# A third place per key block for the second mixture's routing steps

## What was changed

Another `count` and another `route` are yielded in every key block, behind the weighted sums (`apply`). The steps themselves are the same ones and as many; a block now takes up to three of them and not two, until they are all done. In the last unit there is no routing and the items do nothing.

```diff
                                 for jb in range(8):
                                     yield "count", b, jb
                                     yield "route", b, jb
                                     if jb < 7:
                                         yield "score", b, jb + 1
                                     yield "count", b, jb
                                     yield "route", b, jb
                                     yield "apply", b, jb
+                                    yield "count", b, jb
+                                    yield "route", b, jb
                                     if not route and jb:
                                         for ch in range(3 * jb - 3, 3 * jb):
                                             yield "row", b, ch
                                     if b < last and jb == 3:
                                         yield "base", b + 1, 0
                                     if b < last and jb in (4, 5):
                                         yield "turned", b + 1, jb - 4
```

## The computation

```python
def gated_unit(x):                      # x: 4 x 1024 x 128
    uv = silu(xn @ uv_w.T)              # u: 256, v: 256, base: 128
    base = rope(base[:, :, None, :] * gamma + beta)
    q, k = base[:, :, 0], base[:, :, 1]
    qk = einsum('bis,bjs->bij', q, k) + w_rel[idx]
    kernel = square(relu(qk / sqrt_s))
    out = (u * einsum('bij,bje->bie', kernel, v)) @ o_w.T
    return x * res_scale + out

def mixture(xf):                        # 4096 x 128
    topw, topi = top_k(softmax(xf @ router_w.T), 2)
    topw = topw / (topw.sum(-1, keepdims=True) + 1e-6)
    order = lexsort((-fw, fe))          # by expert, then by weight
    rank = arange(N * K) - starts[se]
    keep = rank < capacity              # 640 for each expert
    ...
    eo = (silu(disp @ wg) * (disp @ wu)) @ wd
    return zeros.at[st].add(eo[se, pos] * (sw * keep))
```

## The kernel as it stood

| what | value |
|---|---|
| time, median of 3 runs | 4235.03 us (4231.71 to 4238.08) |
| profiled execution, its time | 4240.92 us |
| span of its profile | 4239.0 us |
| TensorE busy | 3327.3 us (78%) |
| VectorE busy | 2755.6 us (65%) |
| ScalarE busy | 2530.8 us (60%) |
| GpSimd busy | 1358.6 us (32%) |

### One profiled run, no edit

One profiled execution on the slowest core, in us unless ns is written; L12 is line 12 of the kernel. 1 busy time (PEld: TensorE's weight loads), 2 busy tenths in 40 slices (PEclk: granted clock), 3 DMA queues, 4 the chain that ended last, 5 costly groups with the idle time before them and its releaser, 6 DMA issues. The chain is left out here.

```text
span 4239.0 us, 53746 instructions
## 1 busy us (share of the span) xinstructions
PE 3327.3 (78%) x20124; PEld 1499.6 (35%) x20188; DVE 2755.6 (65%) x4534; ACT 2530.8 (60%) x4165; POOL 1358.6 (32%) x1266
## 2 busy tenths in 40 slices
PE   7995988989868889889898888888797987821127
PEld 4672221222222222222222566456563464311115
DVE  5225988989556666565565676477656324488886
ACT  2221776767768989989997777377643422322225
POOL 0501572010011010010000787188621505138880
PEclk9996999999979999999998999899988999865558
DMA  4111221010021010000000111011120122730000
GB/s 139 37 41 44 48 51 31 17 31 17 2 68 27 1 30 16 16 23 8 16 1 14 25 37 34 19 27 34 33 71 14 38 65 47 92 41 0 10 8 23
DMA packets 140793, 137.36 MB, mean 32 GB/s; under 512 B 42568, under 2 KB 105844, under 8 KB 140532
## 3 DMA queue, kind: packets, MB, share of 16 engines
q1 hardware_dynamic: 130996, 116.08, 12.5%
q0 software_dynamic: 8192, 16.79, 1.7%
q10 hardware_dynamic: 1344, 1.05, 0.1%
HBM read 64.12 MB, written 33.82 MB: 23 GB/s over the span
## 5 line engine op out<-in xcount | busy, mean ns | idle before, releaser
L476 PE MATMUL PS<-t 50*128 50x512 bf16 (+2 forms) x3072 | 743.2, 400 | 190.7 <-ACT t L629 47.3
L609 ACT ACTIVATE t<-PS 128x512 f32<-128x512 f32 x1024 | 532.6, 603 | 236.3 <-PE PS L476 235.5
L748 DVE TENSOR_TENSOR t<-t 128x1536 f32<-128x1536 f32 (+1 forms) x384 | 587.3, 1595 | 121.5 <-ACT t L629 71.3
L664 DVE TENSOR_REDUCE t<-PS 128x1 f32<-128x1024 f32 x512 | 600.9, 1215 | 50.4 <-PE PS L468 46.1
L550 PE MATMUL PS<-t 128*9 128x512 f32 x4096 | 552.0, 612 | 14.6 <-DVE t L748 14.0
L631 ACT ACTIVATE t<-PS 128x1536 f32<-128x1536 f32 (+1 forms) x384 | 477.9, 1311 | 57.1 <-PE PS L476 45.2
L476 PEld LDWEIGHTS PS<-t 50*128 50x128 bf16 (+2 forms) x3072 | 159.1, 94 | 977.6 <-ACT t L629 269.5
L629 ACT ACTIVATE t<-PS 128x1536 f32<-128x1536 f32 (+1 forms) x384 | 477.0, 1311 | 36.9 <-PE PS L476 25.8
L468 PE MATMUL PS<-t 48*128 48x512 bf16 x1024 | 342.7, 405 | 45.5 <-DVE t L664 24.8
L1845 POOL TENSOR_TENSOR t<-t 128x512 f32<-128x512 f32 x128 | 159.7, 1269 | 581.3 <-ACT t L1710 580.8
L2665 PE MATMUL PS<-t 128*128 128x32 f32 x256 | 61.1, 403 | 344.2 <-ACT t L2711 280.9
(11 more groups left out here) (406 smaller groups left out, 6325.5 us busy)
## 6 DMA issues: line engine op xcount, KB each, us to landing
t<-scr SPq DMA_DIRECT2D x336, 64.0 KB
t<-t SPq DMA_DIRECT2D x128, 128.0 KB, 2.3
scr<-t SPq DMA_DIRECT2D x96, 128.0 KB, 1.8
t<-t SPq DMA_DIRECT2D x16, 512.0 KB, 12.6
scr<-t SPq DMA_DIRECT2D x2, 2560.0 KB
t<-scr SPq DMA_DIRECT2D x16, 320.0 KB, 3.7
scr<-t SPq DMA_DIRECT2D x16, 320.0 KB, 2.7
t<-scr SPq DMA_DIRECT2D x48, 48.0 KB
```

The costliest lines, as they stand in the source:

```text
L476: return e.op.matmul(PS[:, bk, :], Kx[p // 4 % 2][lo:lo + rows, j, kb * 128:kb * 128 + 128], Qx[p // 4 % 2][lo:lo + rows, j, hf * 512:hf * ...
L609: e.op.activation(P[x % 4][:, 2 * hf + side, :], PS[:, bank((what, p, k, side, hf)), :], ACT.Exp, scale=S8).then_inc(*PW.up((p, k, side, hf)))
L664: e.op.tensor_reduce(MX[p % 2][:, side, qc:qc + 1], PS[:, 2 * side:2 * side + 2, :].rearrange("p a n -> p (a n)"), AX, ALU.max).then_inc(* ...
L748: e.op.tensor_tensor(o, o, SGM[(12 * p + 3 * blk + ti) % 3][:, 0:nu, :], ALU.mult).then_inc(*DG.up((p, blk, ti)))
```

## Expected

TensorE, running in loop order and waiting on VectorE round trips, was taken as the bound: work ends about 12 us later, 6 us saved at the fetch, net 6 plus 1 to 2 us for the clock; 4242.5 us, range 4235 to 4251.

## Measured

Change in run time: +0.38%.

| | before | with the third place |
|---|---|---|
| time, median of 9 runs | 4234.82 us (4227.39 to 4238.08) | 4249.89 us (4244.82 to 4255.18) |
| ratio to before | 1 | 1.0038, 95% interval 1.0027 to 1.0048 |
| span of the profile | 4239.0 us | 4245.9 us |
| TensorE busy | 3327.3 us | 3325.4 us |
| VectorE busy | 2755.6 us | 2754.8 us |

The kernel became slower by 15 us, 11 to 20 by the interval; 7.5 us had been forecast. The same 53746 instructions run, and over the whole span no engine is busier by more than 1 us. The loss is in waits and in slower products in one stage. That stage is 13.6 us longer in the profiled execution.

What follows compares the result with a forecast made beforehand.

Steps and rivals of the forecast that it cites:

- stalls of the threshold steps: TensorE, first sequence: fifteen threshold steps in five blocks, not seven and a half, 8.26 us per three-step block; about 8 us more stall.
- the tail in the first sequence: Rest of the routing moves beside rotary passes, overlapping less, and the ranks' sums lose cover; together some 9 us more.
- 5 us saved in the second: Second sequence, without the rest of the routing: saves 5 us, set against the 9 us more in the first.
- 6 us saved at the end of the stage: Experts' fetch: stores done before VectorE's last sums, so the fetch follows them in about 1 us; 6 us saved.
- 1 to 2 us for the clock: TensorE: a lower granted clock after more stalls, adding 1 to 2 us to the net 6 us.
- The round trip of 2.25 us: Count to next count via VectorE takes 2.25 us: hidden behind sums (some 3.4 us), barely not behind scores.
- the stores' start 15 us earlier: End of the stage: picks come some 15 us earlier, so the indirect stores are done before the sums.
- The wait for the ranks: Tail, first sequence: the wait for the ranks' sums, 1.80 us before, loses the 3.4 us of sums in front.
- slower by over 0.2%: Outcome class for the whole kernel, chance 0.45; within 0.2% had 0.48, faster by over 0.2% had 0.07.
- The rival: Follow-ups' theory 'pace', not in the prediction: uncovered round trips and the lower clock after them cause the loss; no chance given.

## Looking back

### Why the direction was right and the size was not

Some terms first. In the stage where the change lies TensorE computes, for each of three sequences, eight key blocks (score products and weighted sums), and takes the steps of the next mixture's routing in between. Fifteen of these are threshold steps; the "tail" behind them is the transposition of the masks, two rounds of ranks, and the picks. A step is a round trip: a small product on TensorE, small instructions on VectorE, the next product. The forecast was 4242.5 us, 7.5 us more than before: 8 us of stalls of the threshold steps, 9 us for the tail in the first sequence, 5 us saved in the second, 6 us saved at the end of the stage, and 1 to 2 us for the clock.

**The main cause.** The third place brings the tail from the second sequence into the second half of the first. There TensorE reaches the tail's steps with little work to cover VectorE's long stretches. It costs 21.0 us there, while the second sequence without it wins only 4.9 us. With the third place in the first five blocks alone, and the tail in the second sequence as before, the kernel took 1.0004 (0.9993 to 1.0016) of the time before and the stage was 0.3 us longer; with the whole change it was 1.0038 and 13.6 us.

**The sum as measured**, over the stage: first four blocks +9.8; the blocks behind them, without threshold steps, -9.6; the tail in the first sequence +21.0; the second sequence without it -4.9, and the gate waiting behind the picks +3.9; the fetch no longer held by the stores -6.7. That is +13.5 us; the trace has +13.6, the timed runs +15.1. Slower products are inside these terms and no term of their own. The profiled execution of the changed kernel also took 3.4 us more from the routing's first product to the first threshold count (55.4 and 52.0 us). All six other variants, with the same work up to there, took 52.0, so that is no part of the change.

**What held.** The round trip of 2.25 us from count to count was right: it is in full view where the count behind the sums is followed by the next block's first (idle 1.96 us each time). So was the end of the stage. There the experts' fetch of their tokens waits for GpSimd's 64 indirect stores and for VectorE's last sum, and before the change the stores were last. The fetch was said to come 6 us closer to the last sum, and came 6.7 us closer. With ten of the stores left out of the kernel before, it came closer by the same 6.7 us. The forecast had the stores' start 15 us earlier; measured from the first threshold count it was 11.2 us, which was still enough. The 5 us saved in the second sequence were 4.9. The wait for the ranks was to lose the 3.4 us of sums in front of it, and 1.80 us became 5.23.

**The step that failed first: stalls of the threshold steps, +8 us.** The first four blocks did lose 9.8 us (three uncovered round trips, 6.7 us, and slower products). But the prediction counted what fewer blocks with steps lose and not what the freed ones win. Two steps had waited behind rotary passes on VectorE, with a slower clock after each. Once those steps were done earlier, the second half of the sequence fell from 31.3 to 21.8 us. With only that much of the change the stage was 0.3 us longer: the term is 0 within what a trace can tell.

**The step that was mis-sized: the tail in the first sequence, +9 us.** It was 21.0 us. The waits were seen coming and were 3.3, 5.2 and 3.1 us for the masks, the ranks and the step behind them, 11.6 us in all. The forecast had no term for the tail's own small products in their new place, 4.3 us, and put the clock apart; the score products and weighted sums of that half ran 5.2 us longer than without the tail. The rotary passes are two stretches of 5.3 us on VectorE that compute the next sequence's queries and keys. With them cut short the first wait vanished, the third fell to 0.2 us and the sequence was 10.6 us shorter; the 5.2 us of the ranks stayed.

**The clock, put at 1 to 2 us in all.** The score products of the first sequence took 17.8 and not 12.4 us and the weighted sums 33.4 and not 32.4, so at least 6.4 us, as the mean granted clock of that stretch fell from 0.94 to 0.81. The clock fell behind the wait of 5.2 us, but also behind some of those of 1.96 us (0.56 in the 3.2 us that followed one). The Trainium skill, page "TensorE: Matmul & The Clock Gate", section "What's actually happening", reckons the ramp from the lower clock, for modelling, at under 1% of a typical kernel's span. What the lower clock costs here in the middle of the kernel agrees in size, 6.4 us being 0.15% of 4246 us. It is nearly half of the measured effect all the same.

**The wait that was missed: the gate.** The gate's product on VectorE multiplies the finished sums by u and frees u for the next sequence. VectorE works through ranks and picks before it comes to the gate's product, at 3291.7 us and so 5 us behind the last sums; ScalarE's u waits for the gate, and TensorE's u for ScalarE. Without routing steps in that last block the wait was gone and the start of the second sequence 3.9 us shorter.

**Luck.** The measured 4249.9 us lie inside the stated range of 4235 to 4251 us, near its end, because two errors ran against each other: 8 us of stalls that the net doesn't have stood in for 12 us too little on the tail and the gate's 3.9 us. Without the 8 us the same sum would have forecast no change. The measured ratio is also in the class "slower by over 0.2%", which had 0.45, while the forecast itself stood within 0.2%.

**The rival.** That the exposed round trips are the cause is half true. With the third count between the two halves of the sums, so that 1.7 us of work follow it, the kernel took 1.0008 (0.9996 to 1.0019) and the stage was 10.5 us shorter than with the change. Cover takes most of the loss away, 5.4 us in the first four blocks and 4.2 in the rest of the sequence. But the pace at which the steps are taken isn't enough to lose, since the kernel with that pace and without the moved tail lost nothing. It takes both: the moved tail, and steps with nothing to cover them.

**What stays open.** The times of the two are not additive, so no exact share of the net belongs to cover or to the tail. Open too is the exact share of the rotary passes in the difference: with short passes in both kernels their distance is 10.0 us by the traces and 16.4 us by the medians.

### What to carry to other kernels

In an engine's fixed order every step that waits for another engine needs at least a round trip's worth of work in front of it (2.25 us here, and 5 us for the ranks). Before a step is added, work out the room behind each place, and also what the following blocks win when steps leave them. Finishing side work early pays only as far as the thing it frees was ending the stage (6.7 us here, the stores then ending 30 us too early), and the longest steps belong where the other engine has work to run beside them and the partner has no long passes queued.

### What the runs showed of the hardware

TensorE's granted clock fell behind short waits, and not behind each. In the changed kernel four waits of 1.96 us stood before score products of the first sequence, with TensorE at work between them; behind them the clock was 0.56, 0.69, 1.00 and 0.60, and four score products took 3.41, 2.81, 1.96 and 3.15 us. In the kernel before, a stretch without such waits (TensorE busy 27.57 of 28 us) had 0.99. With 0.8 us as the longest wait in the first four blocks (the third count between the two halves of the sums) the score products there kept their 1.96 us for four.

GpSimd's 64 indirect stores of the changed kernel started about every 1.26 us (0.96 us each). The exception is the stretch beside the second sequence's rotary passes on VectorE (3327.5 to 3338.4 us), where four of them took 1.67 to 1.80 us.
